# A fused vision tower: preparation on two queues, weight loads in parts, weight folding inside the first norm

**Profile.** How to read it: one execution, slowest core, us unless ns; L and a number is a source line. 1 busy time by engine, 2 the same in 40 slices (tenths; PEclk the granted TensorE clock), 3 DMA queues, 4 the chain that set the end, 5 groups by cost and what they waited for, 6 DMA issues and landing times. The chain is left out here.

```text
span 833.4 us, 20884 instructions
## 1 busy us (share of the span) xinstructions
PE 742.3 (89%) x7537; PEld 486.7 (58%) x7537; DVE 440.6 (53%) x666; ACT 525.8 (63%) x975; POOL 240.6 (29%) x263
## 2 busy tenths in 40 slices
PE   2496999999987778999899979999899889799997
PEld 1364666666655438888734469888455422266664
DVE  3275999999995583000059930000288844245555
ACT  1264777777764486666569977666488856544442
POOL 0749788898960000000000000000000046522220
PEclk9697999999999798999989989999899999799999
DMA  2261211212000000000000000000000000001111
GB/s 57 86 187 40 67 50 63 69 50 70 25 28 1 1 0 0 1 0 0 0 1 1 0 1 0 1 0 0 1 1 1 0 0 1 1 26 39 39 50 52
DMA packets 31254, 21.03 MB, mean 25 GB/s; under 512 B 20348, under 2 KB 25962, under 8 KB 31210
## 3 DMA queue, kind: packets, MB, share of 16 engines
q1 hardware_dynamic: 31066, 19.98, 7.9%
q10 hardware_dynamic: 144, 0.46, 0.2%
HBM read 7.84 MB, written 4.19 MB: 14 GB/s over the span
## 5 line engine op out<-in xcount | busy, mean ns | idle before, releaser
L1000 PE MATMUL bank<-big,wt 128*128 (+1 forms) x704 | 139.3, 281 | 5.8 <-DVE ring L972 5.8
L905 POOL CAST halves<-big 128x512 fp32r<-128x512 f32 x16 | 9.7, 609 | 443.3 <-ACT big L893 443.2
L1033 ACT ACTIVATE big<-bank,dvec 128x128 f32 x256 | 94.0, 367 | 50.9 <-PE bank L994 42.1
L1000 PEld LDWEIGHTS bank<-big,wt 128*128 128x128 f32 x704 | 109.9, 197 | 6.6 <-DVE ring L972 6.6
L994 PE MATMUL bank<-big,wt 128*128 (+1 forms) x504 | 109.0, 298 | 0.6 <-issue 0.2
L977 DVE TENSOR_TENSOR ring<-big,entry 128x128 f32<-128x128 f32 x4 | 1.2, 292 | 191.2 <-ACT big L1033 190.9
L619 DVE TENSOR_REDUCE big<-bank 128x16 f32<-128x1024 f32 x64 | 78.0, 1219 | 35.0 <-PE bank L511 34.6
L691 ACT ACTIVATE big<-bank 128x1024 f32<-128x1024 f32 x64 | 65.5, 1024 | 44.6 <-PE bank L524 44.6
L511 PE MATMUL bank<-big 32*64 32x256 f32 x1024 | 73.0, 401 | 20.5 <-POOL big L741 17.4
L994 PEld LDWEIGHTS bank<-big,wt 128*128 128x128 f32 x504 | 75.6, 189 | 20.6 <-issue 15.0
L812 PE MATMUL bank<-halves,mean_r 128*128 128x512 f32 x192 | 72.1, 482 | 16.8 <-DVE halves L907 7.0
(11 more groups left out here) (138 smaller groups left out, 1304.0 us busy)
## 6 DMA issues: line engine op xcount, KB each, us to landing
big<-big SPq DMA_DIRECT2D x64, 128.0 KB, 2.1
big<-in_x SPq DMA_DIRECT2D x32, 128.0 KB, 2.3
out<-big SPq DMA_DIRECT2D x32, 128.0 KB, 1.7
const<-in_consts ACTq DMA_DIRECT2D x1, 450.0 KB, 4.3
wt<-in_L_tok_qkv_w SPq DMA_DIRECT2D x16, 2.0 KB
wt<-in_L_tok_qkv_w SPq DMA_DIRECT2D x4, 32.0 KB
wt<-in_L_attn_A_W SPq DMA_DIRECT2D x1, 128.0 KB
wt<-in_L_attn_B_W SPq DMA_DIRECT2D x1, 128.0 KB
```

The source lines that it names most:

```text
L1000: pe.matmul(bank[g][par], w_b[g], x, start=True, stop=False)
L1033: act.activation(state_at(k, g), bank[g][par], ACT.Tanh, bias=bias).then_inc(ready[g], 1)
```

**Timings so far.**

| | before |
|---|---|
| median of three runs | 837.08 us |
| the profiled execution | 835.18 us |
| its span | 833.4 us |
| mean granted clock of TensorE | 0.952 |
| TensorE busy | 742.3 us (89%) |
| ScalarE busy | 525.8 us (63%) |
| VectorE busy | 440.6 us (53%) |
| GpSimd busy | 240.6 us (29%) |

**Computes.**

```python
def reference(x, ...):                                # x: (4, 64, 64, 64), float32
    h = window_attention(x)       # 8x8 windows, 8 heads of 8, axial rotary encoding of q and k,
                                  # softmax, then @ proj_w.T + proj_b
    h = h + recurrent(layernorm(h))     # 64 -> 128, then 2 layers of
                                        #   s = tanh(s @ A.T + x @ B.T + b) along the sequence
                                        #   x = layernorm(x + s @ C.T + c + x @ D.T + d) * ln_w + ln_b
                                        # and 128 -> 64
    return h + routed_ffn(layernorm(h))  # relu(64 -> 128), 2 layers of shared + routed expert of 16, 128 -> 64
```

**Change tried.**

- Preparation: the weights of q and k come in four transfers with the source repeated along the row, those of v in two, with the order by heads made in the copy out of PSUM; x, q and k go by SyncE's queue, the rest by ScalarE's. The identity comes first, the other constants last. The ones and zeros of `v_den` are set by VectorE and GpSimd, half each. The transposition and placing of x for tiles 0 and 1 stand in this block.
- Attention: the exchange of tiles 0 and 1 is a shuffle on VectorE; the other weights and the experts are sent in ten parts, one behind the exchange of each of tiles 2 to 11.
- `fold_weights` is no block any more: a class `Folding` gives each slot of the first norm a part of its products (TensorE, banks 6 and 7) and of its copies (VectorE alone).
- Both norms centre one slot further ahead and split one slot further ahead; in the first norm TensorE and VectorE are written out slot by slot, without a loop, as TensorE in the second norm was before.

```diff
@@ -147,9 +147,9 @@
         m.mean_r = sb("mean_r", [128, 2, 128], mybir.dt.float32r)
         m.halves = sb("halves", [128, 2, 2, NT], mybir.dt.float32r)
         buffers = attention_buffers(m)
+        attention_signals(m)
         prepare(m, buffers)
         window_attention(m, buffers)
-        fold_weights(m)
         norm_states(m, "in")
...
+    def blank(eng, k):
+
+        rows = slice(64 * k, 64 * k + 64)
+        for n in (1 - k, 3 - k):
+            eng.memset(B.v_den[rows, :, :, :, n * HD:n * HD + HD], 0.0)
+        eng.memset(B.v_den[rows, :, :, :, (2 + k) * HD:(3 + k) * HD], 1.0)
...
         def _(sp):
-            for t in range(2):
-                load_x(m, B, sp, t, t)
-            sp.wait_ge(zeroed, 2)
-            qkv_w = a["L0_tok_qkv_w"]
-            v_rows = qkv_w[2 * FEAT:3 * FEAT, :].rearrange("(c k d) f -> k c d f", c=HEADS // 2, k=2)
+            load_x(m, B, sp, 0, 0)
+            for s in range(HALF):
+                for n in range(2):
+                    sp.dma_start(m.wt[64 * s:64 * s + 64, W_Q + n, :].rearrange("r (p c) -> r p c", p=HALF),
+                                 qkv_w[FEAT * n:FEAT * n + FEAT, :].unsqueeze(1).broadcast_to([FEAT, HALF, FEAT])).then_inc(qk_in, 16)
+            load_x(m, B, sp, 1, 1)
+
+        @block.scalar
+        def _(act):
+            act.dma_start(m.const[:, C_IDENT:C_IDENT + 128], a["consts"][:, C_IDENT:C_IDENT + 128]).then_inc(ident_in, 16)
+            act.wait_ge(zeroed, 1)
             for p in range(HALF):
                 half = slice(64 * p, 64 * p + 64)
-                for s in range(HALF):
-                    sp.dma_start(m.wt[64 * s:64 * s + 64, W_Q:W_K + 1, half],
-                                 qkv_w[0:2 * FEAT, :].rearrange("(n r) c -> r n c", n=2)).then_inc(attn_in, 16)
-                for k in range(2):
-                    for c in range(HEADS // 2):
-                        r = 64 * k + 32 * p + HD * c
-                        sp.dma_start(m.wt[r:r + HD, W_V, half], v_rows[k, c]).then_inc(attn_in, 16)
-                sp.dma_start(m.rows[V_BQ:V_BK + 1, half], a["L0_tok_qkv_b"][0:2 * FEAT].rearrange("(n c) -> n c", n=2))\
-                    .then_inc(vec_in, 16)
-                sp.dma_start(m.rows[V_PROJ:V_PROJ + 1, half], row_of(a["L0_tok_proj_b"])).then_inc(vec_in, 16)
-            sp.dma_start(m.wt[0:FEAT, W_PROJ, :].rearrange("r (c x) -> r c x", x=32)[:, :, 0:2 * HD],
-                         a["L0_tok_proj_w"].rearrange("r (c x) -> r c x", x=2 * HD)).then_inc(attn_in, 16)
-            sp.dma_start(m.rows[V_BV:V_BV + 1, :].rearrange("r (c x) -> r c x", x=32)[:, :, 0:2 * HD],
-                         row_of(a["L0_tok_qkv_b"][2 * FEAT:3 * FEAT]).rearrange("r (c x) -> r c x", x=2 * HD))\
+                act.dma_start(m.wt[half, W_V, half], qkv_w[2 * FEAT:3 * FEAT, :]).then_inc(v_in, 16)
+            act.dma_start(m.wt[0:FEAT, W_PROJ, :].rearrange("r (c x) -> r c x", x=32)[:, :, 0:2 * HD],
+                          a["L0_tok_proj_w"].rearrange("r (c x) -> r c x", x=2 * HD)).then_inc(proj_in, 16)
+            act.wait_ge(zeroed, 2)
+            act.dma_start(m.rows[V_BQ:V_BK + 1, :].rearrange("n (p c) -> n p c", p=HALF),
...
+            act.preload_act_table_set("natural_log_exp_and_others")
+            place_x(m, B, act, 0, 0, m.bank[X1])
+            act.dma_start(m.const[:, 128:C_END], a["consts"][:, 128:C_END]).then_inc(const_in, 16)
+            place_x(m, B, act, 1, 1, m.bank[AV_ODD])
...
+            blank(pool, 0)
+            pool.wait_ge(const_in, 16)
+            for n, c in enumerate((C_MEAN64, C_MEAN128)):
+                pool.tensor_copy(m.mean_r[:, n, :], m.const[:, c:c + 128])
...
-            for n, w in enumerate((W_Q, W_K, W_V, W_PROJ)):
-                last = pe.transpose(m.bank[0][:, 128 * n:128 * n + 128], m.wt[:, w, :], ident)
+            pe.wait_ge(ident_in, 16)
+            turn_x(m, B, pe, 0, 0, m.bank[X1])
+            pe.wait_ge(qk_in, 16 * 4)
+            for n in (W_Q, W_K):
+                last = pe.transpose(m.bank[0][:, 128 * n:128 * n + 128], m.wt[:, n, :], ident)
             last.then_inc(turned, 1)
-            pe.wait_ge(vec_in, 16 * (2 * HALF + 1))
+            pe.wait_ge(v_in, 16 * HALF)
+            pe.wait_ge(proj_in, 16)
+            for n in (W_V, W_PROJ):
+                last = pe.transpose(m.bank[1][:, 128 * n:128 * n + 128], m.wt[:, n, :], ident)
+            last.then_inc(turned, 1)
+            turn_x(m, B, pe, 1, 1, m.bank[AV_ODD])
...
+            by_head = m.bank[1][:, 128 * W_V:128 * W_V + 128].rearrange("f (p c k d) -> f k p c d", p=HALF, c=HEADS // 2, k=2)
             for k in range(2):
-                dve.memset(B.v_den[64 * k:64 * k + 64, :, :, :, (2 + k) * HD:(3 + k) * HD], 1.0)
-            dve.wait_ge(const_in, 16)
...
-def load_rest(m, sp):
+def load_rest(m, sp, part):
...
+    if part in (0, 1):
+        p = part
         half = slice(64 * p, 64 * p + 64)
...
+    if part in (6, 7, 8, 9):
+        l, e = (part - 6) // 2, EXPERTS // 2 * (part % 2)
+        sp.dma_start(m.experts[:, l, e:e + EXPERTS // 2, 0:HID],
+                     a["L0_ffn_Wr"][l, e:e + EXPERTS // 2].rearrange("e h d -> h e d")).then_inc(m.experts_in[l], 16)
+
...
+class Folding:
...
+    def multiply(self, pe, s):
+
+        m, ident, groups = self.m, self.ident, self.groups
+        if s == 0:
             pe.wait_ge(m.rest_in, m.n_rest)
-            pe.matmul(m.bank[NGW][:, 0:64], m.rows, ident[0:64, 0:64], start=True, stop=True).then_inc(small, 1)
-            for g in range(NGW):
-                for n, (w, mv, plus) in enumerate(jobs[4 * g:4 * g + 4]):
-                    dst = m.bank[g][:, 128 * n:128 * n + 128]
-                    if mv is ident and not plus:
-                        last = pe.transpose(dst, w, ident)
-                        continue
-                    last = pe.matmul(dst, w, mv, start=True, stop=not plus)
-                    if plus:
-                        last = pe.matmul(dst, ident, mv, start=False, stop=True)
-                last.then_inc(turned, 1)
-            pe.wait_ge(small_out, 1)
-            pe.wait_ge(weights, NGW)
-            product_sums(m, pe, m.bank[NGW + 1], (D_B0, D_C0, D_C1, D_B1, D_OUT)).then_inc(small, 1)
+            pe.matmul(self.even[:, 0:64], m.rows, ident[0:64, 0:64], start=True, stop=True).then_inc(self.small, 1)
+        if 1 <= s <= 2 * groups:
+            g, second = (s - 1) // 2, (s - 1) % 2
+            if not second and g == 1:
+                pe.wait_ge(self.small_out, 1)
+            if not second and g >= 2:
+                pe.wait_ge(self.weights, g - 1)
+            for n in range(2 * second, 2 * second + 2):
+                w, mv, plus = self.jobs[4 * g + n]
+                dst = self.bank_of(g)[:, 128 * n:128 * n + 128]
+                if mv is ident and not plus:
+                    last = pe.transpose(dst, w, ident)
+                    continue
+                last = pe.matmul(dst, w, mv, start=True, stop=not plus)
+                if plus:
+                    last = pe.matmul(dst, ident, mv, start=False, stop=True)
+            if second:
+                last.then_inc(self.turned, 1)
...
+        if s == 2 * groups + 2:
+            pe.wait_ge(self.weights, groups)
+            product_sums(m, pe, self.odd, (D_B0, D_C0, D_C1, D_B1, D_OUT)).then_inc(self.small, 1)
+        if s == 2 * groups + 3:
             for n, w in enumerate((W_B0, W_D0)):
+                last = pe.matmul(self.even[:, 128 * n:128 * n + 128], m.wt[:, W_IN, :], m.wt[:, w, :],
...
+    def keep(self, dve, s):
+
+        m, groups = self.m, self.groups
+        if s == 1:
+            dve.wait_ge(self.small, 1)
+            dve.tensor_copy(m.vec[:, :], self.even[:, 0:64]).then_inc(self.small_out, 1)
+        if 3 <= s <= 2 * groups + 1 and s % 2 == 1:
+            g = (s - 3) // 2
+            dve.wait_ge(self.turned, g + 1)
+            at = W_FIN0 + 4 * g
+            dve.tensor_copy(m.wt[:, at:at + 4, :].rearrange("p n c -> p (n c)"), self.bank_of(g)[:, :])\
+                .then_inc(self.weights, 1)
+        if s == 2 * groups + 3:
+            dve.wait_ge(self.small, 2)
+            dve.tensor_copy(m.dvec[:, D_B0:D_OUT + 1], self.odd[:, D_B0:D_OUT + 1])
+        if s == 2 * groups + 4:
+            dve.wait_ge(self.small, 3)
             for p, slot in enumerate((W_B0, W_IN)):
                 half, other = slice(64 * p, 64 * p + 64), slice(64 * (1 - p), 64 * (1 - p) + 64)
+                dve.tensor_copy(m.wt[half, slot, :], self.even[half, 0:128])
                 dve.memset(m.wt[other, slot, :], 0.0)
+            dve.tensor_copy(m.wt[:, W_D0, :], self.even[:, 128:256])
+        if s == 2 * groups + 5:
             for slot, scale in ((W_B1, V_LW0), (W_D1, V_LW0), (W_OUT0, V_LW1), (W_OUT1, V_LW1)):
+                dve.tensor_scalar(m.wt[:, slot, :], m.wt[:, slot, :], m.vec[:, scale:scale + 1], None, m.ALU.mult)
...
+            def exchange(t, n):
+
+                dve.wait_ge(S.copied, t * 2 + n + 1)
```

(227 more changed lines are left out.)

40 lines of the change are left out of this document (4 added, 36 removed).

**Effect.** Change in run time: -3.8%.

The new kernel takes 805.06 us (median of four executions, 802.85 to 808.05) against 837.29 us on the same chip: a ratio of 0.9618, 95% interval 0.9577 to 0.9658. In the traced executions the spans are 806.3 and 833.4 us, 27.1 us apart.

The account below looks back on a forecast made before the run. The prediction took three successive stretches on the path to the end as additive: start 9.5, backlog 7 and folding 9.5 us, together 26 us, so 837.1 becomes 811 us, between 803 and 819 us.

Parts of the forecast that it names:

- the three terms: Start 9.5 us, backlog 7 us and folding 9.5 us, one behind the other on the path, so their gains add.
- Start, 9.5 us forecast: Before GpSimd's first rotation: fewer transfers on two queues end sooner, and shuffles replace the two first exchanges; 9.5 us.
- The forecast's own parts, 7.4 us and 1.5 to 2 us: At the start: first q/k product from 20.41 us to near 13 us; VectorE shuffles take off another 1.5 to 2 us.
- the first q/k product, put near 13 us: At the start: remaining constants, issued at about 7 us and landing about 4 us later, end preparation; product near 13 us.
- Loads ahead of tile 2's exchange, 7 us: Attention's queue: with loads in parts behind each exchange, most of GpSimd's 10.2 us and VectorE's 10.1 us waits goes; 7 us.
- Folding, 12 us off and 2.5 us charged back, 9.5 us: Before and in the first norm: the 12 us block goes, its copies move into the norm's slots; 9.5 us net.
- The charge: First norm: 2.5 us charged back for about 5 us of VectorE copies, mostly hidden in its some 16% idle time.
- a lost turn per slot: First norm: folding in strict order on TensorE and VectorE costs each of fourteen slots 2 us, 28 us; slower, chance 0.03.
- Its 839 us: Kernel's end, about 839 us, if the first norm grew by 28 us from lost slot time; slower, chance 0.03.
- Second norm left unchanged: Second norm: left unchanged in the forecast, with no term in the sum.

**Why the prediction was right, and where its steps missed.**

The forecast was 811 us, between 803 and 819; the kernel takes 805.06 us. The main cause is the one it named, idle time that the same work no longer waits through: TensorE is busy for 741.0 us instead of 742.3 while the span of the traced execution falls from 833.4 to 806.3 us. This happens at three places in a row, and at a fourth that the forecast left at zero. In the two traces the gains are 9.2 us at the start, 8.7 us in the attention's queue, 7.4 us in folding and first norm and 3.3 us in the second norm; 1.5 us are given back behind the first norm, where the recurrence starts at a lower clock (over eight traces it falls from 355.6 to 352.4 us as the granted clock of its first 10 us rises from 0.67 to 0.84). That these 27.1 us lie so near the forecast sum of 26 is partly luck: the three terms missed by -0.3, +1.7 and -2.1 us, and +3.3 and -1.5 us stood in none. Undone one at a time, the preparation, the order of the loads, the folding and the norms' distance cost 10.3, 7.0, 5.4 and 8.1 us by the medians, with a scatter of some us in each.

- *Start, 9.5 us forecast: 9.2 us.* The forecast's own parts, 7.4 us and 1.5 to 2 us, make 8.9 to 9.4. With the old preparation alone put back, GpSimd started 7.6 us later and the kernel took 815.34 us; the shuffles gave 2 us, as from the first q/k product to the first rotation it takes 3.4 us with them and took 5.5 us before. That the first q/k product, put near 13 us, comes at 13.11 is luck: the constants were to end the preparation, landing near 11 us. They were there at 9.28 us; TensorE waited until 9.72 us for x of tile 1, sent last on SyncE's queue, and its small products behind that ended the block at 12.50 us.
- *Loads ahead of tile 2's exchange, 7 us: 8.7 us, and 9.8 in a second trace.* The mechanism held, and so, about, did the size. With the loads sent in one piece again, GpSimd's wait for the exchange rose from 3.8 to 8.05 us and the kernel took 812.02 us, 7.0 us more; the exchange was issued 2.0 us later but released GpSimd 4.1 us later, behind the experts on its queue. The Trainium skill, in "DMA: Bandwidth & Descriptors" under "Queues, rings and completion order", says that each DMA engine takes a ring's descriptors in order; the trace agrees with that in these two numbers. From GpSimd's first rotation to the last expert copy the kernel with the loads in one piece took 237.3 us, the new one 230.8 and 229.6 us in two traces, which is 6.5 and 7.6 us for the loads; the other 2.2 us, up to the 239.4 before, go with what else changed there and are not parted. A part of what the wait costs is the clock: before, the granted clock over tiles 0 and 1 and the long wait (36.92 to 70.81 us) was 0.80, in the new kernel 0.88 over the same work, which took 26.7 instead of 33.9 us.
- *Folding, 12 us off and 2.5 us charged back, 9.5 us: 7.4 us.* The charge was mis-sized. The norm went from 37.8 to 42.4 us, 4.6 us, and that hides two larger numbers: with the folding as a block the norm three slots ahead takes 35.4 us, so the distance gave 2.4 us and the folding took 7.0. I had counted the copies on VectorE, which the idle share did nearly hide. What I did not price is TensorE in its strict order: thirteen one-column products in one slot keep the next variance waiting, VectorE idles 3.46 us, and the granted clock falls to 0.69 and stays near it to the end of the norm and over the first 10 us of the recurrence (0.67, against 0.75 before). Without these products the norm takes 37.4 us, only 2.0 above the norm without any folding, and the recurrence 352.8 instead of 355.5 us; how this divides between the stall and the lower clock was not parted. The way that the forecast named for the time to end slower, a lost turn per slot, thus exists, but in one slot of fourteen and its followers. Its 839 us put the 28 us on top of the 2.5 already charged; with 28 in place of 2.5 the sum gives 836.6 us, no slower than before.
- *Second norm left unchanged: 3.3 us.* This step failed: the forecast put it at nothing and gave no reason. With both norms back at the old distance the second took 53.41 us against 48.43, at a granted clock of 0.92 in both; before it took 51.76 us at 0.96, so the gain of 3.3 us is what the lower clock left of some 5; in a trace where the clock stood at 0.97 the norm at the new distance took 46.91 us. Before, TensorE was busy for 44.2 of these 51.76 us, so 7.5 us of waiting were to be had.
- *The rest.* The traced pair gives 27.1 us, the medians 32.2. The new kernel's trace is one of its longer executions (808.05 us) and that of before lies below its timed ones (835.18 us against 836.73 to 837.8). The new kernel's ten executions lie between 799.94 and 808.67 us and follow the mean granted clock, from 0.969 down to 0.953. That the clock differs between executions is measured; what sets it in each is open. In the new kernel's first trace sixteen q/k products took 1.99 us at 13.11 us, after TensorE had been idle for most of the time, and the next sixteen 1.09 us at 16.90 us, though the profile's row up to 13.11 us shows a granted clock of 1.00; from 20 to 30 us, with TensorE idle up to 25.66 us, the granted clock was 0.51, about its lower level. Around the start of the attention it stayed low for longer there (0.88 from 27.70 to 54.38 us) than over the same work in the second trace (0.97). The Trainium skill, in "TensorE: Matmul & The Clock Gate", Part 1, says "the default state is throttled, and activity releases the throttle", and that one kernel measures differently from run to run; the trace agrees with the first in the durations of these products and with the second in 0.88 against 0.97, while the row of 1.00 ahead of them differs.

**What to carry to other kernels.**

Look at what stands ahead of an urgent transfer on its queue: loads that nobody needs for 200 us cost about 7 us by standing ahead of one exchange; behind it no engine was seen to wait for them. Work folded into a pipeline's slots is priced by the engine that takes it in strict order: the copies were nearly free, one slot with thirteen small products cost 5 us in the norm and, through the lower clock behind it, about 2 us more. That speaks for spreading such products over the slots, which was not tried. And count an engine's waiting before calling it full: 85% busy left 3 to 5 us for one more slot of distance.

**What the runs showed of the hardware that was not expected.**

The exchange of neighbouring rows as a shuffle on VectorE takes 0.74 us for 128x512 values, two of them a tile, against 2.4 to 3.4 us for the issue alone of the four transfers that do the same in the new kernel. Products of one column still take TensorE some 0.14 us a pass, 3.5 us for 26 passes, two a product, from 274.03 to 277.56 us. And the same kernel, with the same instructions, scatters by 1.1% with TensorE's mean granted clock.
